# Graph attention, two layers: adjacency cast by transfers, masks made in place, jobs at new positions

## What was changed

Adjacency is loaded by GpSimd's own transfers, 256 rows each, which turn int32 into bf16 on the way and write into the mask buffer itself. VectorE then makes the mask in place, four passes of 128 x 2048 a graph; ScalarE makes none. The two int32 buffers go. Of 64 units, 24 are masked by TensorE and 40 by VectorE (21 and 43 before). All tables of positions are new; a piece of adjacency may be loaded as soon as the layer 1 attention of the graph two before has read the same piece of the buffer. At the start GpSimd issues all four transfers of the first graph ahead of its other work, and TensorE folds the weights of layer 1 after job cc, not after k.

```diff
-MASKED_BY = ("ssss" "sssm" "ssss" "ssss"
-             "ssmm" "msms" "ssmm" "mssm"
-             "sssm" "smsm" "sssm" "ssmm"
-             "mssm" "ssdm" "mssm" "sssm")
+MASKED_BY = ("sssm" "msss" "msss" "ssss"
+             "msss" "mmss" "mssm" "sssm"
+             "ssss" "mssm" "msms" "mssm"
+             "msms" "smsm" "msms" "msmm")
 
 SP_AT = {
-    2: [("xT", 1)], 16: [("raw5", 0)], 17: [("raw6", 0)], 19: [("raw7", 0)],
-    23: [("raw0", 1)], 26: [("partsq", 1)],
-    30: [("partsk", 1), ("shift", 1)], 31: [("raw1", 1)], 35: [("stackq", 1)], 37: [("stackk", 1)],
-    38: [("stackr", 1)], 40: [("store0", -2)], 42: [("x", 0), ("raw2", 1)], 51: [("raw3", 1)], 52: [("raw4", 1)],
-    55: [("store1", -2)],
+    5: [("xT", 1)], 7: [("shift", 1)], 9: [("partsq", 1), ("partsk", 1)], 23: [("stackr", 1)], 25: [("x", 0)],
+    31: [("stackq", 1), ("stackk", 1)], 37: [("store0", -2)], 44: [("store1", -2)],
 }
 PE_AT = {
-    0: [("out0", -2)], 3: [("out7", -2)], 6: [("out4", -2)], 7: [("ctx0", -1)], 9: [("out6", -2)], 10: [("out3", -2)],
-    11: [("ctx1", -1)], 14: [("out1", -2), ("ctxT", -1)], 15: [("out2", -2)], 17: [("wo", -1), ("out5", -2)],
-    19: [("q", 1)], 22: [("k", 1)], 27: [("x1T", -1)], 30: [("cc", 1)], 32: [("h0", -1)], 35: [("fi", -1)],
-    39: [("h1", -1)], 62: [("v0", 1)], 63: [("v1", 1)],
+    6: [("out5", -2)], 9: [("ctx1", -1)], 13: [("out7", -2)], 15: [("ctxT", -1), ("out4", -2), ("wo", -1)],
+    19: [("out6", -2), ("k", 1), ("q", 1)], 20: [("out3", -2)], 27: [("out2", -2)], 29: [("cc", 1)],
+    30: [("out0", -2)], 33: [("x1T", -1), ("out1", -2)], 38: [("h0", -1), ("fi", -1)], 39: [("v0", 1)],
+    43: [("h1", -1), ("ctx0", 0)], 51: [("v1", 1)],
 }
 ACT_AT = {
-    2: [("mask1", 0)], 4: [("acc2", -1), ("acc3", -1)], 8: [("mask2", 0)], 12: [("mask3", 0)], 14: [("ctxT", -1)],
-    15: [("mask4", 0)], 17: [("mask5", 0)], 19: [("q", 1), ("mask6", 0)], 22: [("k", 1)], 24: [("mask7", 0)],
-    26: [("x1T", -1)], 30: [("cc", 1)], 32: [("h0", -1)], 35: [("fi", -1)], 36: [("acc0", 0), ("acc1", 0)], 39: [("h1", -1)],
-    62: [("v0", 1)], 63: [("v1", 1), ("mask0", 1)],
+    6: [("acc2", -1), ("acc3", -1)], 15: [("ctxT", -1)], 19: [("k", 1), ("q", 1)], 30: [("cc", 1)], 33: [("x1T", -1)],
+    38: [("acc0", 0), ("h0", -1), ("fi", -1), ("acc1", 0)], 39: [("v0", 1)], 43: [("h1", -1)], 51: [("v1", 1)],
 }
 POOL_AT = {
-    6: [("pow1", -1)], 17: [("pow3", -2)], 22: [("pow2", -2), ("hsum", -1)], 51: [("residual", 0)],
+    2: [("pow1", -1)], 16: [("residual", 0)], 21: [("adj0", 1)], 25: [("adj1", 1), ("pow2", -2)], 35: [("hsum", -1)],
+    40: [("pow3", -2)], 41: [("adj2", 1)], 52: [("adj3", 1)],
 }
 DVE_AT = {
-    1: [("out7", -2)], 5: [("out4", -2)], 7: [("ctx0", -1)], 9: [("out6", -2), ("out3", -2)], 10: [("ctx1", -1)],
-    12: [("out1", -2)], 14: [("out2", -2)], 16: [("wo", -1), ("out5", -2), ("stats1", -1)], 17: [("aggr1", -1)],
-    18: [("stats3", -2), ("q0", 1)], 21: [("k0", 1), ("norm1", -1)], 25: [("aggr3", -2)],
-    26: [("stats2", -2)], 27: [("cc", 1)], 32: [("xsum", 1)], 34: [("aggr2", -2), ("keep0", -1), ("keep1", -1)],
-    35: [("atts0", -1)], 38: [("atts1", -1)], 42: [("atts2", -1)], 45: [("atts3", -1)],
-    46: [("atts4", -1)], 54: [("atts5", -1)], 56: [("atts6", -1), ("norm2", -2)], 58: [("atts7", -1)],
-    59: [("norm3", -2)], 62: [("out0", -1)],
+    3: [("mask2", 0)], 5: [("out5", -2)], 8: [("ctx1", -1), ("mask3", 0), ("keep1", -1)],
+    9: [("norm3", -3), ("out7", -2)], 13: [("out4", -2), ("wo", -1)], 14: [("stats1", -1)],
+    16: [("out6", -2), ("aggr1", -1)], 18: [("k0", 1), ("q0", 1), ("out3", -2)], 21: [("keep0", -1)],
+    23: [("norm1", -1)], 24: [("out2", -2)], 25: [("cc", 1)], 26: [("out0", -2)], 27: [("stats3", -2)],
+    31: [("out1", -2)], 34: [("stats2", -2)], 35: [("aggr3", -2)], 37: [("xsum", 1)], 38: [("aggr2", -2)],
+    39: [("atts0", -1)], 41: [("atts1", -1)], 42: [("ctx0", 0)], 43: [("atts2", -1)], 44: [("atts3", -1)],
+    46: [("mask0", 1)], 53: [("atts4", -1)], 55: [("atts5", -1)], 56: [("mask1", 1), ("norm2", -2)],
+    62: [("atts6", -1), ("atts7", -1)],
 }...
-            def load_raw(b, t):
-
-                if b * T + t >= RAW:
-                    sp.wait_ge(masks_made, b * T + t - RAW + 1)
-                sp.dma_start(raw[t % RAW][:], adjT[b, t * 128:(t + 1) * 128, :]).then_inc(raw_in[t % RAW], 16)
...
-            for t in range(RAW):
-                load_raw(0, t)
...
-                    pe.wait_ge(masks_made, b * T + t + 1)
+                    pe.wait_ge(masks_made, b * PIECES + t // PT + 1)
...
-                        if me == 0 and name == "k":
+                        if me == 0 and name == "cc":
                             fold_second_layer()
...
-            def make_mask(b, t):
-
-                if b > 1:
-                    act.wait_ge(atts_made, (b - 1) * T)
-                m = t % RAW
-                act.wait_ge(raw_in[m], (b * (T // RAW) + t // RAW + 1) * 16)
-                act.activation(masks[b % 2][:, t], raw[m][:], ACT.Relu, bias=cutoff[:], scale=-BIG).then_inc(masks_made, 1)
...
+            def load_adjacency(b, i):
+
+                if b > 1:
+                    pool.wait_ge(atts_made, (b - 2) * T + PT * (i + 1))
+                pool.dma_start(masks[b % 2][:, PT * i:PT * (i + 1)],
+                               adjT[b, PT * i * 128:PT * (i + 1) * 128].rearrange("(t p) n -> p t n", p=128)
+                               ).then_inc(adj_in[i], 16)
+
             pool.memset(ones[:], 1.0)
+            for i in range(PIECES):
+                load_adjacency(0, i)
...
-            def make_mask(b, t):
...
+            def make_mask(b, i):
+
+                dve.wait_ge(adj_in[i], (b + 1) * 16)
+                at = masks[b % 2][:, PT * i:PT * (i + 1)]
+                dve.tensor_scalar(at, at, 0.0, BIG, ALU.is_le, ALU.mult).then_inc(masks_made, 1)
```

More of the change, by code:

```diff
@@ L144, in build_fast @@
     SUMS = 2 * VW + 1
-    RAW = 2
+    PIECES = 4
+    PT = T // PIECES
     LAST_LAG = 3
@@ L175, in build_fast @@
         half = sb("half", [128, 1], F32)
-        cutoff = sb("cutoff", [128, 1], F32)
         usq = sb("usq", [D, 2], F32)
@@ L186, in build_fast @@
         xT_sb = sb("xT_sb", [D, N], F32)
-        raw = [sb(f"raw{i}", [128, N], I32) for i in range(RAW)]
         masks = [sb(f"mask{i}", [128, T, N], BF16) for i in range(2)]
@@ L267, in build_fast @@
         xb_made = sem("xb_made")
-        raw_in = [sem(f"raw{i}_in") for i in range(RAW)]
+        adj_in = [sem(f"adj{i}_in") for i in range(PIECES)]
         masks_made = sem("masks_made")
@@ L391, in job @@
             def job(name, me):
-                if name[:3] == "raw":
-                    load_raw(me, int(name[3]))
-                elif name[:5] == "stack":
+                if name[:5] == "stack":
                     load_stack(me, name[5])
@@ L425, in _ @@
                     for name, me in jobs_at(SP_AT, b, pos, B):
-                        if not (b == -1 and name in ("xT", "raw0", "raw1")):
+                        if not (b == -1 and name == "xT"):
                             job(name, me)
@@ L555, in job @@
                     pe.wait_ge(part0_made, 2 * me + 2)
+                    if me == 0:
+                        pe.wait_ge(pool_step, 4)
                     for s in range(2):
@@ L685, in job @@
                     read_acc(me, int(name[3]))
-                    return
-                if name[:4] == "mask":
-                    make_mask(me, int(name[4]))
                     return
@@ L799, in _ @@
             pool.memset(half[:], 0.5)
-            pool.memset(cutoff[:], BIG / 2.0)
             pool.memset(exponent[:], -0.5).then_inc(pool_step, 1)
@@ L838, in job @@
                     split_sum(me)
+                elif name[:3] == "adj":
+                    load_adjacency(me, int(name[3]))
                 elif name[:3] == "pow":
@@ L851, in _ @@
                     for name, me in jobs_at(POOL_AT, b, pos, B):
-                        job(name, me)
+                        if not (b == -1 and name[:3] == "adj"):
+                            job(name, me)
         @block.vector
@@ L867, in mask_unit @@
                 to = weights_of(b, u)
-                dve.wait_ge(masks_made, b * T + t + 1)
+                dve.wait_ge(masks_made, b * PIECES + t // PT + 1)
                 dve.wait_ge(exp_done, b * UNITS + u + 1)
```

## The computation

```python
def _L0_gnn_ref(node_features, adjacency_matrix, Wq, Wk, Wv, Wo, bo):
    # 8 heads of 16
    scores = jnp.einsum('bhqd,bhkd->bhqk', q, k) / jnp.sqrt(jnp.float32(d))
    mask = adjacency_matrix[:, None, :, :] > 0
    scores = jnp.where(mask, scores, jnp.float32(-1000000000.0))
    w = jax.nn.softmax(scores, axis=-1)
    ctx = jnp.einsum('bhqk,bhkd->bhqd', w, v)
    return ctx.transpose(0, 2, 1, 3).reshape(b, n, h * d) @ Wo + bo

def _L1_gnn_ref(x, adj, W, a):
    h = jnp.einsum('bsf,of->bso', x, W)
    e = f_i[:, :, None] + f_j[:, None, :]      # f = h @ halves of a
    e = jnp.where(e >= 0, e, ALPHA * e)
    att = jax.nn.softmax(jnp.where(adj > 0, e, NEG), axis=2)
    return jnp.einsum('bij,bjo->bio', att, h)

x = _layernorm(x + _L0_gnn_ref(x, adj, ...), axis=-1)
x = _layernorm(x + _L1_gnn_ref(x, adj, ...), axis=-1)
```

## The kernel as it stood

| | |
|---|---|
| profiled execution, its own time | 875.27 us |
| its span | 873.3 us |
| TensorE busy (weight loads apart) | 746.5 us (85%) |
| VectorE busy | 679.1 us (78%) |
| ScalarE busy | 662.8 us (76%) |
| GpSimd busy | 115.8 us (13%) |
| chain that ended last | TensorE 52%, ScalarE 22%, issue 14%, VectorE 10% |
| two consecutive q projections in the chain of waits | begin at 344.97 and 446.58 us |
| transfers | 73.75 MB, 30.1% of 16 DMA engines on the hardware queue |

### Its profile

How to read it: one execution, slowest core, us unless ns; L and a number is a source line. 1 busy time by engine, 2 the same in 40 slices (tenths; PEclk the granted TensorE clock), 3 DMA queues, 4 the chain that set the end, 5 groups by cost and what they waited for, 6 DMA issues and landing times.

```text
span 873.3 us, 26949 instructions
## 1 busy us (share of the span) xinstructions
PE 746.5 (85%) x11504; PEld 371.9 (43%) x11504; DVE 679.1 (78%) x1092; ACT 662.8 (76%) x798; POOL 115.8 (13%) x93
## 2 busy tenths in 40 slices
PE   6377978879988899789988899889998899988982
PEld 4122333335633365234543356233653346434862
DVE  3367877797768987799769997689877987789484
ACT  4499998887778976898678986789778986897120
POOL 4000100030002120022001120120200220121040
PEclk9599999998999999999999999999999999999997
DMA  5556124521235132332335024341324322101001
GB/s 163 121 168 145 32 102 134 127 32 50 90 118 112 30 101 92 124 74 62 110 104 131 14 86 133 99 99 39 110 78 138 56 70 78 50 2 51 2 12 40
DMA packets 41983, 73.75 MB, mean 84 GB/s; under 512 B 3073, under 2 KB 20226, under 8 KB 41858
## 3 DMA queue, kind: packets, MB, share of 16 engines
q1 hardware_dynamic: 41858, 71.97, 30.1%
HBM read 55.05 MB, written 16.91 MB: 82 GB/s over the span
## 4 chain that ended last, share of the span: by engine, by line
PE 52%; ACT 22%; issue 14%; DVE 10%; ACTq 1%; POOL 0%; DVEq 0%; POOLq 0%
ACT weights L664 16%; PE acc L495 13%; PE slot L541 11%; PE slot L453 9%; DVE weights L877 5%; PE slot L465 4%; PE slot L552 3%; DVE atts L921 2%; PE slot L590 2%; PE slot L612 2%; PE slot L566 2%; ACT atts L699 1%; ACT hst L742 1%; ACT mask L672 1%; PE slot L596 1%
## 5 line engine op out<-in xcount | busy, mean ns | idle before, releaser
L664 ACT ACTIVATE weights<-slot 128x1024 f32<-128x1024 f32 x504 | 484.1, 1039 | 80.0 <-PE slot L453 55.8
L877 DVE SCALAR_TENSOR_TENSOR weights<-mask,weights 128x1024 f32<-128x1024 bf16 x336 | 405.9, 1246 | 67.4 <-ACT weights L664 61.4
L495 PE MATMUL acc<-weights,vst 64*17 64x512 f32 x4096 | 290.4, 603 | 1.6 <-ACT weights L664 1.1
L453 PE MATMUL slot<-qst,kst 49*32 49x512 f16 x4096 | 221.9, 393 | 79.4 <-DVE atts L921 24.5
L453 PEld LDWEIGHTS slot<-qst,kst 49*32 49x32 f16 x4096 | 65.3, 91 | 245.9 <-ACT weights L664 91.5
L541 PEld LDWEIGHTS slot<-hst,atts 128*128 128x128 f32 x896 | 104.3, 191 | 35.5 <-issue 20.9
L465 PE MATMUL slot<-mask,same 64*32 64x512 bf16 x1344 | 116.1, 392 | 0.6 <-ACT mask L672 0.6
L541 PE MATMUL slot<-hst,atts 128*128 128x129 f32 x896 | 113.8, 280 | 3.0 <-DVE turn L934 2.9
L814 POOL TENSOR_TENSOR rstd<-vareps,exponent 128x4 f32<-128x4 f32 (+1 forms) x24 | 38.7, 1614 | 467.2 <-DVE vareps L948 467.2
L894 DVE SCALAR_TENSOR_TENSOR atts<-turn,hst,mask 128x1024 f32<-128x1024 f32 x64 | 82.5, 1313 | 2.5 <-ACT turn L751 2.2
L495 PEld LDWEIGHTS acc<-weights,vst 64*17 64x17 f32 x4096 | 66.7, 94 | 25.8 <-PE acc L495 4.8
(11 more groups left out here) (126 smaller groups left out, 582.6 us busy)
## 6 DMA issues: line engine op xcount, KB each, us to landing
raw<-in_adjT SPq DMA_DIRECT2D x64, 512.0 KB, 3.6
q_scratch<-atts SPq DMA_DIRECT2D x24, 256.0 KB
k_scratch<-atts SPq DMA_DIRECT2D x24, 256.0 KB
qst<-q_scratch SPq DMA_DIRECT2D x16, 384.0 KB
kst<-k_scratch SPq DMA_DIRECT2D x16, 384.0 KB
xT_sb<-in_xT SPq DMA_DIRECT2D x8, 512.0 KB, 4.6
x_sb<-in_x SPq DMA_DIRECT2D x8, 512.0 KB, 4.3
out<-x SPq DMA_DIRECT2D x16, 256.0 KB, 2.7
```

The lines of the kernel that those rows point to most:

```text
L453: mm = pe.matmul(ps[VW * i:VW * (i + 1), j * HALF:(j + 1) * HALF], kst[b % 2][rows, p, keys], qst[b % 2][rows, p, cols], start=True, stop= ...
L495: mm = pe.matmul(acc[VW * i:VW * i + HD + 1, g * HALF:(g + 1) * HALF], vst[b % 2][rows, t, g * HG + i], weights_of(b, 4 * n + 2 * g + i // ...
L664: act.activation(to, ps[:], ACT.Exp, scale=SCALE / GROWN ** 2).then_inc(exp_done, 1)
L877: dve.scalar_tensor_tensor(out=to.rearrange("p (j n) -> p j n", j=2), in0=masks[b % 2][:, t, c * HALF:(c + 1) * HALF].unsqueeze(1).to_broa ...
```

## Measured

The kernel now needs 7.4% less time.

The changed kernel takes 808.69 us (median of four runs, 805.75 to 810.66) against 873.16 us beside it, a ratio of 0.9257 with a 95% interval of 0.9217 to 0.9298: faster by 64.5 us. The prediction was 850 us, in a range of 824 to 878 us.

The account below looks back on a forecast made before the run. TensorE, busy 89.80 of 100 us, was taken as nearest to full. Batches of 98 us instead of about 101.6 give 24 us over seven, first batch and tail about 4, the start loses about 4: 850 us, range 824 to 878.

Parts of the forecast that it names:

- With 91.2 + 2.1 = 93.3 us of work at an estimated 95% fill, a batch takes 98 us.: TensorE in a steady batch: its work plus the added masks, with gaps mostly filled, gives 3.4 us less than about 101.6.
- Three more units masked by TensorE, 2.1 us.: TensorE masks 24 units a batch instead of 21, at 0.69 us each, so it gets 2.1 us more work.
- What was removed is thus mostly off the engine that bounds.: Steady batch: 9.3 us of mask passes leave ScalarE, while TensorE, nearest to full, gets 2.1 us more; gain must fill gaps.
- VectorE's own terms: VectorE, per batch: three fewer masked units save 3.7 us; four new mask passes cost 0.6 us each, 2.4 us together.
- Filling the gaps by spreading the out jobs and moving v0, v1 and ctx0.: TensorE's some 10 us of gaps a batch: out jobs reach positions 6 to 33; v0, v1, ctx0 enter the second half.
- First batch and tail, 4 us less.: First batch, with ScalarE busy 93.98 of 100 us, and a shorter tail together give about 4 us more gain.
- Start, 4 us more.: Start: 4 MB of adjacency compete with loads of xT and the stacks, at DMA share 0.60 already; loses about 4 us.
- The strongest way to the other side, a VectorE that waits for adjacency.: adj0, position 41 to 46: if its transfer takes 12 us or more, VectorE stalls about 5 us a batch; near 885 us.

## Looking back

### Why the prediction was right in direction and wrong in size

The forecast was faster by 23 us; the kernel became faster by 64.5 us. The main cause is that TensorE's gaps were closed over the whole graph by parts that pay only together: out jobs spread over positions 6 to 33, masked units moved to TensorE to match, and a ScalarE with room. In the steady stretch a graph takes 91.4 us instead of 101.8: TensorE's idle time fell from 10.5 to 2.7 us a graph and its busy time from 91.2 to 88.7. Taken back alone from the changed kernel (808.69 us), each part loses much of the gain: the out jobs at the old positions took 861.42 us, the old split 866.78 us, eight spare passes a graph that give ScalarE its old load 838.99 us. Made alone in the kernel before (873.16 us), two parts gave nothing: the new mask making in the old places took 882.29 us, the spread out jobs 885.36 us. The new split alone was not tried. Part of the gain goes with TensorE's granted clock: three of five graphs before had a mean of 0.97 or 0.98, all five after had 1.00, and between graphs at 1.00 the gain is 8.8 us of the 10.4.

- *"With 91.2 + 2.1 = 93.3 us of work at an estimated 95% fill, a batch takes 98 us."* This is the step that failed. It took TensorE's busy time as work that cannot shrink and to which three masked units add. Measured is 91.4 us a graph, less than the supposed work: 88.7 us busy, three more units included, at a fill of 97%. With that fill the supposed 93.3 us would still have taken 96.2 us, so of the miss of 6.6 us a graph some 1.8 us are the fill and some 4.8 us the work. In sum the forecast had 24 us from seven batches; the five graphs timed and the rest of the units behind them gave 51.9 + 17.4 = 69.3 us. Busy time has room in it. A row of TensorE goes on for a tail after the next group could have started, and this tail counts as busy while nothing follows. The timeline of TensorE in the kernel before shows scores, masks, scores and values in the stretch where ScalarE and VectorE set the pace (start, us, group):

```profile
383.70 0.40 PE L453 MATMUL slot<-qst,kst 49*32 49x512 f16 x8
...
383.92 0.67 PE L465 MATMUL slot<-mask,same 64*32 64x512 bf16 x8
...
384.43 0.41 PE L453 MATMUL slot<-qst,kst 49*32 49x512 f16 x8
...
384.66 1.04 PE L495 MATMUL acc<-weights,vst 64*17 64x512 f32 x16
...
385.52 0.40 PE L453 MATMUL slot<-qst,kst 49*32 49x512 f16 x8
```

  and the same four groups in the changed kernel:

```profile
330.46 0.41 PE L439 MATMUL slot<-qst,kst 49*32 49x512 f16 x8
330.69 0.67 PE L451 MATMUL slot<-mask,same 64*32 64x512 bf16 x8
330.98 0.59 PE L439 MATMUL slot<-qst,kst 49*32 49x512 f16 x8
331.21 1.23 PE L481 MATMUL acc<-weights,vst 64*17 64x512 f32 x16
332.07 0.83 PE L439 MATMUL slot<-qst,kst 49*32 49x512 f16 x16
```

  The first scores are 0.40 us busy (0.38 us each single matmul), yet the mask group starts 0.22 us behind them: about 0.16 us at the end of each matmul's row is tail. From the first start to the group behind the four it is 1.82 us before (385.52 - 383.70) and 1.61 us after (332.07 - 330.46), and no row calls any of it idle. The trace's start times of the single matmuls show where the 0.21 us lie: after, the last four of the masks start together with the first four of the next scores, and the last four of these with the first four of the values; before, each group starts behind the other. This pair shows the kind of room and not its usual size: over the five graphs the median from a mask group's start to the next group's is 0.40 us in both kernels, the mean 0.55 us before and 0.41 us after. For the whole, an estimate: with 0.16 us taken off the end of every matmul's row, TensorE's busy time is 84.8 us a graph before and 84.7 us after. So some 2.4 of the 2.6 us by which it fell were tails that a following group now covers, and the three more masked units added nothing on balance. The Trainium skill, in "Perfetto Trace Analysis", section "Identifying the Most-Contended Engine", says that matmul busy time is not a good measure of the distance to roofline since matmuls are pipelined, and that the share of the peak matmul rate and the busy share of weight loads are better. The trace fits: in one graph weight loads were busy for 45.34 of 101.70 us before (45%) and 47.13 of 90.80 us after (52%), while matmul busy time fell from 91.51 to 88.05 us.
- *Three more units masked by TensorE, 2.1 us.* From a mask group's start to the next group's the median is 0.40 us, so three cost about 1.2 us where TensorE is full: the term was nearly twice too large. Its price of 0.69 us was the group's busy time, tail included.
- *"What was removed is thus mostly off the engine that bounds."* It held in the old schedule, where making the masks anew (off ScalarE, four passes more for VectorE) left a graph at 102.5 us. It stops being true once the gaps are closed: ScalarE's old load put back on the changed kernel cost 30 us, 3.0 us in each steady graph and 9.5 us in the stretch from the middle of the first graph to the middle of the second, where the granted clock was lower as well (0.89 against 0.96). The prediction judged the two changes singly and priced no interplay. VectorE's own terms were near: the new pass took 704 ns where 0.6 us was estimated.
- *Filling the gaps by spreading the out jobs and moving v0, v1 and ctx0.* The mechanism was right: with the out jobs alone put back, 52.7 us of the gain went. That they could be spread only together with the split was not seen; with the old split VectorE was busy for 20.96 of 21 us around the turn from one graph to the next. With the old mask making, the spread out jobs took 102.5 us a graph under the old split and 99.3 us under the new one (869.47 us in all). The other new positions are worth some 4.9 us a graph by estimate: 94.4 us with all positions new and ScalarE loaded as before, 99.3 us with the others old; the mask making differs too between these two.
- *First batch and tail, 4 us less.* The stretch from the middle of the first graph to the middle of the second gave 3.6 us and the tail behind the last product with the values 1.2 us: about the forecast.
- *Start, 4 us more.* It was 9.9 us. SyncE's part of the timeline, before and after:

```profile
11.67 2.05 SPq L354 DMA_DIRECT2D q_scratch<-atts  x3
...
18.13 0.91 SPq L360 DMA_DIRECT2D shift_scratch<-negshift  x1
...
23.59 0.79 SPq L384 DMA_DIRECT2D kst<-k_scratch  x2
```

```profile
20.65 0.35 SPq L350 DMA_DIRECT2D shift_scratch<-negshift  x1
21.05 2.01 SPq L344 DMA_DIRECT2D q_scratch<-atts  x3
...
32.77 0.79 SPq L374 DMA_DIRECT2D kst<-k_scratch  x2
```

  The first unit needs the stacks of q and k, which SyncE stores in parts and loads again. The parts of q leave at 21.05 instead of 11.67 us, now behind the shift in SyncE's order, and the stack of k is issued 9.2 us later. The new transfers cost as well: with the new mask making in the old order of jobs, the parts left at 14.64 us, the stack of k was issued at 25.92 us and the first unit still began at 41.05 us, with a DMA share of 1.03 from 26 to 41 us. So competing transfers, the prediction's reason, are one part; the order, which it did not price, is another. How the 9.9 us divide was not tried alone.
- *The strongest way to the other side, a VectorE that waits for adjacency.* It did not come about: the casting transfers landed after 5.5 us (median), not 12 or more, and VectorE waited for them 6.8 us in the whole run, 6.3 us of it once.

### What to carry to other kernels

Busy time of TensorE is no floor. A group that nothing follows counts its tail, so busy time can fall while work grows: here from 91.2 to 88.7 us a graph with three more units masked. Take the price of a group from start to next start where the engine is full (0.40 us for a mask group, in the median), not from its busy time (0.67 us). Where three engines take turns at the limit within one period, look at windows within it and balance them there; in this kernel, moving one engine's work alone gave nothing until the other engines' shares of the same stretch moved with it, so judge such parts jointly.

### What the runs showed of the hardware beyond that

GpSimd's addition of the bias to x took 2540 ns in the median after and 5194 ns before, the same instruction on the same tile. VectorE and GpSimd seem to hold each other up there. GpSimd and VectorE in the timeline of the changed kernel:

```profile
360.40 2.57 POOL L819 TENSOR_TENSOR x_sb<-x_sb,bo_all 128x1024 f32<-128x1024 f32 x1 [34.91 <-DMA x_sb<-in_x]
```

```profile
360.67 3.39 DVE L866 SCALAR_TENSOR_TENSOR weights<-mask,weights 128x1024 f32<-128x1024 bf16 x1
```

The masked unit that VectorE began while GpSimd added took 3.39 us instead of 1.24, and ended 1.1 us after the addition. Before, an addition that began at 406.95 us, behind the start of three masked units of 3.48 us together, took 5.52 us: there it was GpSimd's work that grew longer. In six of the eight additions before, three masked units in a row kept to about 1.2 us each and the addition took 4.6 to 5.5 us. The Trainium skill, in "GPSIMD Engine Reference", section "1. Specifications", says that GpSimd shares its SBUF interfaces with VectorE and names VectorE instructions with two SBUF inputs as a source of contention. A masked unit has two, and both cases fit; which of the two engines waits was not tried alone.
